# Twelve small GpSimd writes between the row gathers of a graph attention layer

**Profile.** One profiled execution on the slowest core, in us unless ns is written; L12 is line 12 of the kernel. 1 busy time (PEld: TensorE's weight loads), 2 busy tenths in 40 slices (PEclk: granted clock), 3 DMA queues, 4 the chain that ended last, 5 costly groups with the idle time before them and its releaser, 6 DMA issues. The chain is left out here.

```text
span 3111.2 us, 63232 instructions
## 1 busy us (share of the span) xinstructions
PE 2311.1 (74%) x12504; PEld 1682.2 (54%) x12504; DVE 2365.8 (76%) x9742; ACT 1517.1 (49%) x4803; POOL 1660.5 (53%) x1700
## 2 busy tenths in 40 slices
PE   8826667766676666766676667667664999999998
PEld 6625445545555545545554555455542666666666
DVE  5538888888888888888888888888884566556556
ACT  5525565565555556556556655655652122122211
POOL 0077777777777777777777777777750000000000
PEclk9957788778877887788778787778776999999999
DMA  6656666656666666666666666566652010111011
GB/s 192 202 170 189 183 177 186 183 180 183 185 180 178 190 181 177 189 182 178 177 189 183 178 189 182 177 189 182 177 142 72 27 41 32 36 41 41 27 41 37
DMA packets 237361, 454.79 MB, mean 146 GB/s; under 512 B 58038, under 2 KB 167698, under 8 KB 237138
## 3 DMA queue, kind: packets, MB, share of 16 engines
q0 software_dynamic: 80544, 229.59, 28.0%
q1 hardware_dynamic: 155386, 222.20, 21.0%
q10 hardware_dynamic: 1207, 1.09, 0.1%
HBM read 409.72 MB, written 43.00 MB: 146 GB/s over the span
## 5 line engine op out<-in xcount | busy, mean ns | idle before, releaser
L623 POOL DMA_INDIRECT rows<-table,idx x1666 | 1646.6, 988 | 535.8 <-issue 474.3
L716 PE MATMUL bank<-msg,oh 128*128 128x260 f32 x3332 | 986.4, 458 | 10.9 <-DVEq L99 10.0
L716 PEld LDWEIGHTS bank<-msg,oh 128*128 128x128 f32 x3332 | 750.1, 232 | 149.1 <-DVEq L99 10.4
L918 ACT ACTIVATE msg<-rows,we 128x65 f32<-128x65 f32 x1904 | 478.6, 334 | 0.4
L741 PE MATMUL bank<-ident_b,ohT 128*128 128x128 bf16 x1680 | 190.5, 300 | 258.3 <-ACT oh L911 132.8
L1175 DVE TENSOR_TENSOR msg<-rows,bank 128x520 f32<-128x520 f32 x595 | 376.8, 688 | 1.1 <-ACT carry L938 0.9
L809 PE MATMUL bank<-rows,msg 128*128 128x256 f32 x1536 | 340.6, 378 | 0.0
L796 PE MATMUL bank<-rows 128*128 128x512 f32 x768 | 336.8, 596 | 4.6 <-DMA rows<-in_L_ffn_W 4.6
L809 PEld LDWEIGHTS bank<-rows,msg 128*128 128x128 f32 x1536 | 288.4, 189 | 51.4 <-issue 10.6
L1020 ACT ACTIVATE msg<-bank,b_sb 128x512 f32<-128x512 f32 (+1 forms) x200 | 134.5, 678 | 366.3 <-PE bank L796 348.6
L741 PEld LDWEIGHTS bank<-ident_b,ohT 128*128 128x128 bf16 x1680 | 159.7, 138 | 278.0 <-ACT oh L911 271.2
(11 more groups left out here) (199 smaller groups left out, 3394.3 us busy)
## 6 DMA issues: line engine op xcount, KB each, us to landing
dst_b<-in_dst SPq DMA_DIRECT2D x122, 896.0 KB
rows<-table,idx POOLq DMA_INDIRECT x1666
tab_w<-table SPq DMA_DIRECT2D x121, 134.5 KB
x_w<-in_x_rows SPq DMA_DIRECT2D x121, 128.0 KB
x_mid<-x_o SPq DMA_DIRECT2D x119, 128.0 KB
table<-msg SPq DMA_DIRECT2D x50, 269.0 KB, 3.2
rows<-x_mid SPq DMA_DIRECT2D x26, 512.0 KB, 3.8
msg<-in_x_rows SPq DMA_DIRECT2D x51, 256.0 KB, 3.3
```

Of the source, the lines that this page charges most:

```text
L623: pool.indirect_dma_start(rows[:, slot, t, :], None, table, bass.IndirectOffsetOnAxis(ap=idx[slot][:, t:t + 1], axis=0), bounds_check=None ...
L716: mm = pe.matmul(psA, oh[:, of, t, :], msg[:, of, t, :], start=(t == 0), stop=(t == TILES - 1))
L918: ins = act.activation(head_cols(msg[:, s, t, :])[:, h, :], head_cols(rows[:, at.slot(), t, 0:HC1])[:, h, :], ACT.Copy, scale=we[:, t, h:h ...
```

**Old kernel.**

- median of three runs: 3110.89 us (3110.61 to 3111.72)
- the profiled execution's own time: 3112.93 us
- its span in the profile: 3111.2 us
- GpSimd (POOL) busy: 1660.5 us, 53% of the span, 1700 instructions
- VectorE (DVE) busy: 2365.8 us, 76%
- TensorE (PE) busy: 2311.1 us, 74%
- ScalarE (ACT) busy: 1517.1 us, 49%
- gathers, line 623: 1666, 988 ns each, 1646.6 us busy
- idle time of GpSimd just before gathers: 535.8 us, of which 474.3 us put down to "issue"
- first and last gather begin at: 151.7 us and 2304.7 us

**Computes.**

```python
src, dst = edge_index[0] + loops, edge_index[1] + loops
h = (layernorm(x) @ W).reshape(n, H, C)                 # n = 12500, H = 4, C = 64
alpha = leaky_relu((h*att_src).sum(-1)[src] + (h*att_dst).sum(-1)[dst], 0.2)
alpha = exp(alpha - segment_max(alpha, dst)[dst])
alpha = alpha / (segment_sum(alpha, dst)[dst] + 1e-16)
out = segment_sum(alpha[:, :, None] * h[src], dst)      # h[src]: one row gathered for each edge
x = x + relu(layernorm(out + bias) * gamma + beta)
# routing: mean of the tokens -> Wr -> softmax -> capacity -> the two best of 8 experts
y = sum_e w_e * (gelu(layernorm(x) @ W1[e] + b1[e]) @ W2[e] + b2[e])
x = x + layernorm(y + layernorm(x))
```

**Modification.** Behind each gather, except the sixth (which stands ahead of the wait of the seventh) and the last of the step, GpSimd writes 128 zeros of 4 bytes to partition 0. Each of the places has its own 128 columns of a new tile, `space`, which nothing reads. Each write adds one to a semaphore of its own, on which GpSimd waits before the gathers of the next step, and so for the twelve writes of the step before. Nothing else is touched.

```diff
+        space = sb("space", [1, TILES, 128])
...
+        s_spaced = sem("s_spaced")
...
+                spaces = [t for t in range(TILES) if t not in (FIRST_ROW - 1, TILES - 1)]
+                if at.off > -1:
+                    pool.wait_ge(s_spaced, at.k * (RING * len(spaces)) + (at.off + 1) * len(spaces))
+                    hold(pool, s_granted)
                 for t in range(TILES):
                     if t == FIRST_ROW:
                         pe2.wait(pool, "lT^", at, -2)
                         hold(pool, s_granted)
                     pool.indirect_dma_start(rows[:, slot, t, :], None, table,
                                             bass.IndirectOffsetOnAxis(ap=idx[slot][:, t:t + 1], axis=0),
                                             bounds_check=None, oob_is_err=False).then_inc(s_rows[slot], 16)
+                    if t in spaces:
+                        pool.memset(space[:, t, :], 0.0).then_inc(s_spaced, 1)
```

**Forecast.** The prediction took GpSimd's chain of gathers to bound the second stage; 1,428 writes x 0.14 us = 200 us gave 3,311 us, and it took 3,300 us, since a part may hide in the 0.30 us, with a range of 3,105 to 3,420 us.

**After the run.** Slower: a run takes 3.1% more time than it did.

The changed kernel takes 3207.3 us (median of eight executions, 3205.83 to 3211.13) against 3111.03 us for eight executions of the kernel before on the same chip: 96 us more, a ratio of 1.0309 with an interval of 1.0298 to 1.0321. That is slower, as forecast, inside the range, and about half of the 189 us forecast.

What follows compares the result with a forecast made beforehand.

Steps and rivals of the forecast that it cites:

- GpSimd sets the pace, and what lengthens its chain lengthens the kernel: Second stage: gathers follow every 1.25 us and fill nearly all of 2,153 us, so anything added to GpSimd's chain lengthens it.
- 1,428 writes at 0.14 us each: GpSimd's chain: 12 writes in each of 119 steps, priced by distance to the next start, add 200 us.
- the forecast's sum: Whole kernel: 1,428 x 0.14 = 200 us on top of the kernel before, thus 3,311 us.
- The 0.30 us between one gather and the next stay: Between gathers on GpSimd: the idle 0.30 us remains beside the write, so 200 us are added, though a part may hide.
- the likeliest case: Whole kernel: slower by over 0.2%, at 3,300 us, with a chance of 0.66.
- its lower end: Whole kernel: the fastest time in the predicted range, 3,105 us.
- A write may bring an idle stretch of its own: At each write on GpSimd: an idle stretch of up to about 0.1 us more.
- the upper end of the range: Whole kernel: the slowest time in the predicted range, 3,420 us.
- The added wait costs nothing: GpSimd's added wait in each step: it is for writes that ended a gather earlier, so it costs nothing.
- The way to the faster side: Between gathers: a write replaces the 0.30 us, giving 1.09 us instead of 1.25, 228 us saved, about 2,883 us; chance 0.24.
- A write that fits wholly into the gap leaves the time as it was: Between gathers: the next gather starts when it did, so the time stays at 3,111 us; chance 0.10 for within 0.2%.

**Why the forecast of a slower kernel was right, and its size double.**

**The main cause.** GpSimd sets the pace of the stage that gathers, and the writes stand in its chain. From the first to the last gather the stretch grew from 2,153.0 to 2,250.0 us, 97 us, and the kernel by 96 us. A write's price isn't its duration but what of it doesn't fit into the gap that stands between two gathers anyway: the next gather starts no sooner than about 0.305 us behind the one before it, and, in the median, no sooner than 0.159 us behind the write. A write of 128 columns lasts 0.195 us, so the gap is 0.350 us in place of 0.305, and 1,428 x 0.045 = 64 us. Nineteen pauses of some 0.67 us, one in every sixth step (13 us), writes above their median (11 us) and gathers that last 993 instead of 988 ns (8 us) make the rest.

| write behind a gather | duration (median) | idle before the next gather (median) | end of a gather to the start of the next (median) | over the kernel before on the same chip |
|---|---|---|---|---|
| none, only the semaphore and the wait | - | 0.305 us | 0.305 us | -0.1 us |
| 4 columns | 0.092 us | 0.217 us | 0.305 us | +18.6 us |
| 64 columns | 0.141 us | 0.163 us | 0.305 us | +16.3 us |
| 128 columns, the change | 0.195 us | 0.159 us | 0.350 us | +96.3 us |
| 256 columns | 0.302 us | 0.159 us | 0.457 us | +249.4 us |

(The records of a gather and its write can overlap by a few ns, so the second and third column can add up to slightly more than the fourth.)

Up to 64 columns the write lies in the gap, and only some 16 to 19 us remain, 12 of them in the nineteen pauses and the rest in longer gathers. Above, each 0.05 us costs 1,428 x 0.05 = 71 us.

**Point by point.**

- *GpSimd sets the pace, and what lengthens its chain lengthens the kernel.* Right: in the same 400 us VectorE's busy time fell from 343.61 to 329.56 us, so it waited more, and the stage grew by just what GpSimd's distances grew.
- *1,428 writes at 0.14 us each, the distance from one write to the next start at the kernel's beginning.* Too small for a write between gathers, where the next start comes 0.350 us behind the gather: the write's whole 0.195 us counts there, and the 0.16 us behind it. Right as the price of a write that follows a write: with all twelve writes of a step together ahead of its first gather the kernel took 3311.67 us, 199 us more than before, where the forecast's sum was 3,311 us.
- *The 0.30 us between one gather and the next stay.* This is the step that failed. It was carried into the likeliest case nearly whole (3,300 us), although the forecast named in the same place that a part might hide. The idle time before the gathers fell by 196.9 us. Behind a write it is 0.16 us and not 0.30, so the term is 0.045 us (64 us) in place of 0.14 us (200 us), before the 32 us of pauses, longer writes and longer gathers, which the forecast didn't have. That the range held the result is due to its lower end, set by a write that fits into the gap.
- *A write may bring an idle stretch of its own.* So it does, 0.16 us, but in the gap's place and not on top of it. As the upper end of the range this term was also added up wrongly: up to 0.1 us more for each of 1,428 writes on top of 3,311 us is 3,454 us, and not 3,420.
- *The added wait costs nothing.* Right: with the increments and the wait and no write the kernel took 3112.79 us against 3112.86 us.
- *The way to the faster side: the 0.30 us belong to a gather that directly follows a gather.* It had a chance of 0.24 and is ruled out here: from gather to gather it is 1.30 us and not the 1.09 us of that way. A shorter write doesn't open it either: with writes of 4 columns, 0.09 us long, a kernel of 3,040 us would have come of the 0.16 us behind a write alone, and 3131.45 us were measured, as the idle time grew back to 0.22 us.
- *A write that fits wholly into the gap leaves the time as it was.* Nearly right, but 128 columns are too long for it: with 64 columns the next gather starts 0.305 us behind the one before it, as in the kernel before, and the kernel is slower by 0.52%.

**What isn't settled.** Three things.

Why some gathers and writes are long. The traces show when they are, and that is no proof of the cause. In the changed kernel 25 of the 29 writes that last more than 0.05 us above their median, the longest of 711 ns among them, overlap one kind of VectorE instruction, that of line 1178, which runs 240 times; of the others none exceeds 289 ns. All gathers above 1.23 us, up to 1.66 us, overlap it too. With the twelve writes of a step in one row ahead of its first gather no write met this instruction, and the longest took 270 ns. Lines of the changed kernel with a long gather:

```profile
1004.84 0.68 DVE L1178 TENSOR_SCALAR ohT<-dst_b,node 128x896 bf16<-128x896 int32 x1
1004.97 1.63 POOL L629 DMA_INDIRECT rows<-table,idx  x1 [0.16 <-issue]
1005.80 0.68 DVE L1178 TENSOR_SCALAR ohT<-dst_b,node 128x896 bf16<-128x896 int32 x1
```

What the nineteen pauses are. They stand behind the first gather of every sixth step with 4, 64, 128 and 256 columns, and are missing in the kernel before, in the one with the increments and no write, and in the one with the twelve writes in a row; no experiment was made on them.

What GpSimd does in the 0.30 us behind a gather. It was shown only that a write may run in it.

**What to carry to other kernels.**

When an engine is saturated by one kind of instruction, look at the idle time between two of them before you price a new one: it is a turnover that other work may partly fill. Price the newcomer by the larger of the two distances (gather to gather, and newcomer to gather), from starts and not from durations: here about 0.14 us of work behind each gather cost 0.5% of the time, 0.195 us cost 3.1%, and the same twelve writes in one block cost 6.4%. So small jobs that GpSimd must do anyway beside indirect DMAs are cut to the gap's size and spread, one to a gap. Only memsets on one partition were tried here; another job's price is to be measured.

**What the runs showed of the hardware.**

- Two indirect DMAs of 128 rows on GpSimd start 1.25 us apart, 0.95 us busy and 0.30 us idle, and twelve increments of a semaphore and a wait in each step's stream leave that as it is: 3112.79 us against 3112.86 us.
- A memset starts right at the end of the gather ahead of it, with no idle time, and runs inside the 0.30 us. It lasts 0.09, 0.14, 0.195 and 0.30 us for 4, 64, 128 and 256 columns on one partition.
- A gather behind a memset starts some 0.16 us after its end, but not before some 0.30 us after the gather ahead, so behind 4 columns the idle time is 0.22 us. That holds for the medians: with 4 columns 22 of 1,428 gathers start before the record of a longer write's end, still 0.30 us after the gather ahead.
- With memsets between the gathers, of whatever size, one pause comes in every sixth step: in the changed kernel 0.83 us idle instead of 0.16 us, nineteen times, 13 us in all. Its cause is open.
- Sums of busy and idle time gave 100.7 us for the change, the gathers' starts 97.0 us. The Trainium skill, "Perfetto Trace Analysis", section "GPSIMD Engine Instruction", advises to time such instructions by the distance of their starts rather than by their reported duration; here the starts are the ones that agree with the measured 96.3 us.
